# A graph attention layer: one-hots by edge made by comparison on VectorE, one-hots by node made two slots ahead

## The edit

VectorE compares each edge's own node number with a row of 64 numbers and writes the one-hots by edge into one of three buffers, in the slot in which they are summed. TensorE makes the one-hots by node alone, for the step two slots ahead, and ScalarE copies them to one of four buffers. The buffers lie in `x_first`, which is no longer needed then. `neg_rel` becomes `rel`, with the sign turned.

```diff
-        hots = sb("hots", [P, 2, 2, QUAD * W])
+        NHOT, EHOT = 4, 3
+        near_hots, edge_hots = after_first[:, 0:NHOT], after_first[:, NHOT:NHOT + EHOT]
...
                         if b >= HELD and t == t0 + 1:
-                            pool.wait_ge(s_matched, HOTS_TO[slot_of(q - AHEAD)])
+                            pool.wait_ge(s_matched, q - AHEAD + 2)
...
-            def copy_hots(v):
-                act.wait_ge(s_matched, HOTS_TO[v])
-                if steps_to(v - 1) >= 1:
-                    act.wait_ge(s_byedge, steps_to(v - 1))
-                if steps_to(v - 2 - SLOT - LAG) >= 1:
-                    act.wait_ge(s_summed, steps_to(v - 2 - SLOT - LAG))
...
-                    one = act.activation(hots[:, v % 2, :, :].rearrange("p k n -> p (k n)"), ps_t[:, :], ACT.Relu, bias=1.0)
...
+            def copy_hots(q):
+                b, g = STEPS[q]
+                n = (STEP[b][g][1] - STEP[b][g][0]) * W
+                act.wait_ge(s_matched, q + 1)
+                if q >= NHOT:
+                    act.wait_ge(s_byedge, q - NHOT + 1)
+                act.activation(near_hots[:, q % NHOT, 0:n], ps_t[:, 0:n], ACT.Relu, bias=1.0).then_inc(s_copied, 1)
...
+            def hots_by_edge(q):
+                b, g = STEPS[q]
+                t0, t1 = STEP[b][g]
+                pairs = (t1 - t0) // 2
+                if q >= EHOT:
+                    dve.wait_ge(s_summed, q - EHOT + 1)
+                dve.tensor_tensor(
+                    edge_hots[:, q % EHOT, 0:pairs * P].rearrange("p (k j n) -> p k j n", j=2, n=W),
+                    iota_n[:, 0:W].rearrange("p (a b n) -> p a b n", a=1, b=1).to_broadcast([P, pairs, 2, W]),
+                    rel[:, columns(b, 0, TILES[b])].rearrange("p (j t a) -> p t j a", j=2, a=1)[:, t0 // 2:t1 // 2]
+                    .to_broadcast([P, pairs, 2, W]), ALU.is_equal)
...
                     if step_in(v - SLOT - LAG) is not None:
+                        hots_by_edge(step_in(v - SLOT - LAG))
                         weigh(step_in(v - SLOT - LAG))
...
-                    for k in range((t1 - t0) // 2):
-                        one = pe.matmul(ps_t[:, QUAD * W + k * P:QUAD * W + (k + 1) * P],
-                                        codes[:, b % CBUF, t0 * W + k * P:t0 * W + (k + 1) * P], node_code[:, :],
-                                        start=True, stop=True)
...
+            def match(q):
+                b, g = STEPS[q]
+                t0, t1 = STEP[b][g]
+                if q >= 1:
+                    pe.wait_ge(s_copied, q)
+                if g == 0:
+                    pe.wait_ge(s_code[b % CBUF], 32 * (b // CBUF + 1))
+                pe.matmul(ps_t[:, 0:(t1 - t0) * W], node_code[:, :], codes[:, b % CBUF, t0 * W:t1 * W],
+                          start=True, stop=True).then_inc(s_matched, 1)
...
             def sum_step(v):
-                pe.wait_ge(s_copied, HOTS_TO[v - 1])
                 pe.wait_ge(s_beside, q + 1)
                 pe.wait_ge(s_weighted, q + 1)
...
-                match(-1)
+                match(0)
+                match(1)
...
-                    if v in HOTS_TO:
-                        match(v)
+                    if step_in(v + 2) is not None:
+                        match(step_in(v + 2))
```

More of the change, by code:

```diff
@@ L131, in graph_attention @@
         src_i = sb("src_i", [P, NT], I32)
-        neg_rel = sb("neg_rel", [P, NT])
+        rel = sb("rel", [P, NT])
         base_bc = sb("base_bc", [P, NH])
@@ L193, in graph_attention @@
         chk_f = chk[:, NT + 1:2 * NT + 1]
+        assert (NHOT + EHOT) * QUAD * W <= T * D
+        after_first = x_first[:, :, :].rearrange("p t d -> p (t d)").rearrange("p (i n) -> p i n", n=QUAD * W)
+        near_hots, edge_hots = after_first[:, 0:NHOT], after_first[:, NHOT:NHOT + EHOT]
         row_less = run_max[0:ROWS, 13:15]
-        dst_i = neg_rel[:, :].bitcast(I32)
+        dst_i = rel[:, :].bitcast(I32)
         ends_dst = in_kv(ENDS, 2, 24, SEQ + 1).bitcast(I32)
@@ L353, in step_in @@
             return FIRST[b] + g if 0 <= b < NB and g < GS[b] else None
-        def slot_of(q):
-            b, g = STEPS[q]
-            return b * SLOT + g
         def chain(v, offset):
@@ L372, in graph_attention @@
         SLOTS = range(SLOT * (NB + 2) + LAG + 9)
[L374 to L383, removed]
         def after(engine, name, semaphore, value):
@@ L418, in load_codes @@
                 if b >= CBUF:
-                    last = (b - CBUF) * SLOT + GS[b - CBUF] - 1
-                    sync.wait_ge(s_matched, HOTS_TO[last + SLOT + LAG])
+                    sync.wait_ge(s_matched, FIRST[b - CBUF + 1])
                 n = HALF[b] * P
@@ L602, in _ @@
                 act.copy(xt_first[:, g % 2, :], ps_a[g % 2][:, 0:QUAD * P]).then_inc(s_xtcopied, 1)
-            def copy_hots(v):
-                act.wait_ge(s_matched, HOTS_TO[v])
-                if steps_to(v - 1) >= 1:
-                    act.wait_ge(s_byedge, steps_to(v - 1))
-                if steps_to(v - 2 - SLOT - LAG) >= 1:
-                    act.wait_ge(s_summed, steps_to(v - 2 - SLOT - LAG))
-                sizes = [0 if q is None else (STEP[STEPS[q][0]][STEPS[q][1]][1] - STEP[STEPS[q][0]][STEPS[q][1]][0]) * W
-                         for q in hots_in(v)]
-                if sizes == [QUAD * W] * 2:
-                    one = act.activation(hots[:, v % 2, :, :].rearrange("p k n -> p (k n)"), ps_t[:, :], ACT.Relu, bias=1.0)
[L614 to L619, removed]
+            def copy_hots(q):
[5 more added lines that the diff above has]
+                act.activation(near_hots[:, q % NHOT, 0:n], ps_t[:, 0:n], ACT.Relu, bias=1.0).then_inc(s_copied, 1)
             def copy_terms(b):
@@ L680, in _ @@
                     copy_q(b)
-                copy_hots(-1)
-                for v in SLOTS:
-                    if v in HOTS_TO:
-                        copy_hots(v)
+                for v in range(-2, SLOTS[-1]):
+                    if step_in(v + 2) is not None:
+                        copy_hots(step_in(v + 2))
                     if chain(v, 4) is not None:
@@ L822, in _ @@
             one = dve.tensor_tensor(
-                neg_rel[:, 0:n].rearrange("p (i t) -> p i t", t=HALF[0]),
-                base_bc[:, 0:full].rearrange("p (i a) -> p i a", a=1).to_broadcast([P, full, HALF[0]]),
-                dst_i[:, 0:n].rearrange("p (i t) -> p i t", t=HALF[0]), ALU.subtract)
+                rel[:, 0:n].rearrange("p (i t) -> p i t", t=HALF[0]),
+                dst_i[:, 0:n].rearrange("p (i t) -> p i t", t=HALF[0]),
+                base_bc[:, 0:full].rearrange("p (i a) -> p i a", a=1).to_broadcast([P, full, HALF[0]]), ALU.subtract)
             for i in range(full, NH):
@@ L828, in _ @@
                 own = columns(b, j * HALF[b], (j + 1) * HALF[b])
-                one = dve.tensor_scalar(neg_rel[:, own], dst_i[:, own], -1.0, base_bc[:, i:i + 1], ALU.mult, ALU.add)
+                one = dve.tensor_scalar(rel[:, own], dst_i[:, own], base_bc[:, i:i + 1], None, ALU.subtract)
             one.then_inc(s_win, 1)
@@ L877, in runs_of_dst @@
                 n, half = TILES[b], HALF[b]
-                d = neg_rel[:, columns(b, 0, n)]
+                d = rel[:, columns(b, 0, n)]
                 if b >= 1:
@@ L1199, in _ @@
             pe.wait_ge(s_wrest, 112 + 32 * EGROUPS)
[L1201 to L1210, removed]
-                                    start=True, stop=True)
-                if byedge is not None:
-                    b, g = STEPS[byedge]
-                    t0, t1 = STEP[b][g]
-                    for k in range((t1 - t0) // 2):
-                        one = pe.matmul(ps_t[:, QUAD * W + k * P:QUAD * W + (k + 1) * P],
-                                        codes[:, b % CBUF, t0 * W + k * P:t0 * W + (k + 1) * P], node_code[:, :],
-                                        start=True, stop=True)
-                one.then_inc(s_matched, 1)
+            def match(q):
[7 more added lines that the diff above has]
+                          start=True, stop=True).then_inc(s_matched, 1)
             def spread_q(v):
@@ L1225, in spread_q @@
                 pe.wait_ge(s_qcopied, b + 1)
-                pe.wait_ge(s_copied, HOTS_TO[v - 1])
+                pe.wait_ge(s_copied, q + 1)
                 if q >= 2:
@@ L1229, in spread_q @@
                 for k in range((t1 - t0) // 2):
-                    one = pe.matmul(ps_q[q % 2][:, k * 2 * D:(k + 1) * 2 * D], hots[:, (v - 1) % 2, 0, k * P:(k + 1) * P],
+                    one = pe.matmul(ps_q[q % 2][:, k * 2 * D:(k + 1) * 2 * D], near_hots[:, q % NHOT, k * P:(k + 1) * P],
                                     q_blk[:, b % QBUF, :], start=True, stop=True)
@@ L1265, in sum_step @@
                 for k in range((t1 - t0) // 2):
-                    one = pe.matmul(sums(b), hots[:, (v - 1) % 2, 1, k * P:(k + 1) * P],
+                    one = pe.matmul(sums(b), edge_hots[:, q % EHOT, k * P:(k + 1) * P],
```

## The computation

```python
# 6250 nodes of 128 features, 200000 edges sorted by target, 8 heads of 16
q, k, v = (x @ Wq + bq, x @ Wk + bk, x @ Wv + bv)
scores = sum(q[dst] * k[src], by head) * 16 ** -0.5 + (edge_attr_64 @ We + be)
e = exp(scores - segment_max(scores, dst)[dst])
probs = e / (segment_sum(e, dst) + 1e-10)[dst]
agg = segment_sum(probs * v[src], dst)
out = layernorm(x + agg @ Wo + bo)
```

## Where the time went without the edit

| | |
|---|---|
| time, median of 3 | 2024.04 us (2020.06 to 2025.88) |
| span of the profiled execution | 2449.4 us |
| TensorE (PE) busy in the profile | 1545.6 us, 63% |
| VectorE (DVE) | 1370.8 us, 56% |
| ScalarE (ACT) | 454.6 us, 19% |
| GpSimd (POOL) | 1496.0 us, 61% |
| gathers (L523), mean of one | 1536, 954 ns |
| chain that ended last | PE 40%, issue 25%, unknown 14%, DVE 10%, POOL 9% |

### Profiler output for the unedited kernel

One profiled execution on the slowest core, in us unless ns is written; L12 is line 12 of the kernel. 1 busy time (PEld: TensorE's weight loads), 2 busy tenths in 40 slices (PEclk: granted clock), 3 DMA queues, 4 the chain that ended last, 5 costly groups with the idle time before them and its releaser, 6 DMA issues.

```text
span 2449.4 us, 25231 instructions
## 1 busy us (share of the span) xinstructions
PE 1545.6 (63%) x6655; PEld 1051.5 (43%) x6655; DVE 1370.8 (56%) x3214; ACT 454.6 (19%) x1496; POOL 1496.0 (61%) x1572
## 2 busy tenths in 40 slices
PE   5354576657665757566656666566766666666566
PEld 4233454435343434444444444344444444444344
DVE  4254575656555655555655656555555555556556
ACT  1011121212121211111111212111211212111112
POOL 4736546666666666666666666666666666666661
PEclk7677788868778777877887887877878778788878
DMA  6423334343334334343434343434334343434331
GB/s 248 160 84 105 94 101 130 107 123 115 118 117 130 109 108 130 107 131 108 129 108 128 111 129 108 128 108 125 112 113 127 110 128 111 126 111 127 108 106 31
DMA packets 115143, 288.11 MB, mean 118 GB/s; under 512 B 45909, under 2 KB 53856, under 8 KB 107960
## 3 DMA queue, kind: packets, MB, share of 16 engines
q0 software_dynamic: 74624, 203.26, 28.3%
q1 hardware_dynamic: 37628, 76.52, 9.4%
q10 hardware_dynamic: 2748, 6.69, 0.7%
HBM read 274.69 MB, written 11.67 MB: 117 GB/s over the span
## 4 chain that ended last, share of the span: by engine, by line
PE 40%; issue 25%; another core or an unknown queue 14%; DVE 10%; POOL 9%; DMA 1%; ACT 1%; DVEq 0%; ACTq 0%; POOLq 0%
PE ps_q L1230 14%; PE ps_a L1266 11%; POOL kv_buf L523 9%; PE ps_e L1242 2%; PE ps_t L1216 2%; PE ps_t L1210 2%; DVE prod L850 1%; DVE score L860 1%; DMA kv_buf<-kv_table,src_i 1%; PE ps_s L1294 1%; DVE wv L870 1%; PE ps_a L1319 1%; DVE run_fwd L912 1%; PE ps_a L1320 1%
## 5 line engine op out<-in xcount | busy, mean ns | idle before, releaser
L523 POOL DMA_INDIRECT kv_buf<-kv_table,src_i x1536 | 1465.6, 954 | 899.6 <-issue 407.5
L1230 PE MATMUL ps_q<-q_blk,hots 128*128 128x256 f32 x1564 | 566.4, 497 | 553.8 <-issue 553.6
L1230 PEld LDWEIGHTS ps_q<-q_blk,hots 128*128 128x128 f32 x1564 | 351.9, 246 | 677.7 <-issue 625.2
L1266 PE MATMUL ps_a<-wv,hots 128*128 128x272 f32 x1564 | 559.9, 490 | 8.5 <-issue 5.6
L613 ACT ACTIVATE hots<-ps_t 128x512 f32<-128x512 f32 x377 | 225.1, 597 | 1784.8 <-remote 1035.1
L850 DVE TENSOR_TENSOR prod<-ps_q,kv_buf 128x512 f32<-128x512 f32 (+1 forms) x392 | 268.7, 685 | 497.8 <-remote 322.7
L870 DVE TENSOR_TENSOR wv<-kv_buf,ps_w 128x512 f32<-128x512 f32 (+1 forms) x392 | 266.3, 679 | 238.8 <-remote 179.5
L1266 PEld LDWEIGHTS ps_a<-wv,hots 128*128 128x128 f32 x1564 | 335.4, 238 | 61.0 <-issue 10.4
L860 DVE TENSOR_REDUCE score<-prod 128x32 f32<-128x512 f32 (+1 forms) x392 | 267.2, 682 | 7.9 <-issue 0.2
L930 DVE TENSOR_TENSOR_SCAN ps_s<-seq_far,seq_left,ps_s 8x512 f32<-8x512 f32 x57 | 72.7, 1275 | 188.0 <-remote 155.0
L1309 PE MATMUL ps_a<-sums_sb,carry_from 128*1 128x136 f32 x112 | 28.0, 342 | 195.2 <-DVE sums_sb L982 154.8
(11 more groups left out here) (157 smaller groups left out, 1398.1 us busy)
## 6 DMA issues: line engine op xcount, KB each, us to landing
edge_f<-in_edge_blk SPq DMA_DIRECT2D x55, 1024.0 KB
kv_buf<-kv_table,src_i POOLq DMA_INDIRECT x1536
kv_table<-kv_buf ACTq DMA_DIRECT2D x12, 512.0 KB, 3.2
xt_blk<-in_x_t SPq DMA_DIRECT2D x114, 32.0 KB
out<-y_out SPq DMA_DIRECT2D x114, 32.0 KB
kv_buf<-in_x_perm SPq DMA_DIRECT2D x5, 512.0 KB
codes<-code_table SPq DMA_DIRECT2D x108, 10.5 KB
code_table<-kv_buf SPq DMA_DIRECT2D x1, 1344.0 KB
```

The lines of the kernel that those rows point to most:

```text
L523: pool.indirect_dma_start(kv_buf[:, b % NBUF, t, :], None, kv_table, bass.IndirectOffsetOnAxis(ap=src_i[:, column:column + 1], axis=0)).th ...
L1230: one = pe.matmul(ps_q[q % 2][:, k * 2 * D:(k + 1) * 2 * D], hots[:, (v - 1) % 2, 0, k * P:(k + 1) * P], q_blk[:, b % QBUF, :], start=True ...
L1266: one = pe.matmul(sums(b), hots[:, (v - 1) % 2, 1, k * P:(k + 1) * P], wv[:, q % 2, 2 * k:2 * k + 2, :].rearrange("p j w -> p (j w)"), sta ...
```

## Expected

The prediction took GpSimd's gathers, nearly always busy, to bound the kernel. From 2024 us it took 4 for the start, 3 for the last slots and 7 for stalls, giving 2010 us, range 1965 to 2036.

## Measured

New time over old: 1.0060, so slower.

The changed kernel takes 2033.5 us (2032.1 to 2038.3) against 2024.0 us before. The two medians lie 9.4 us apart; the ratio over all runs is 1.0060 with an interval of 1.0047 to 1.0072, which is 0.6% slower. The trace of before that the prediction read came from a disturbed execution of 2449.4 us; the experiments brought one of the same kernel with a span of 2023.7 us, as long as its timed runs, and all numbers of before from here on are from that one, called undisturbed.

What follows compares the result with a forecast made beforehand.

Steps and rivals of the forecast that it cites:

- GpSimd is nearly always busy: Gathers on GpSimd in the timed, unprofiled runs: hardly any idle time, with a gather near 1.2 us.
- the sum of 2063 us: Whole profiled execution: 1920 us of gathers, 64 ahead, 35 waiting for the first weigh, 44 behind; above the 2024 timed.
- Almost all of the 165 us of VectorE lies beside the gathers: VectorE in each slot: 392 comparisons of 0.42 us add 165 us, yet 3.3 + 0.4 us stays under 4.8.
- The circle at the start gives 4 us: First slots: the 1.73 us circle of spread, match and copy becomes TensorE's 1.4 us; 12 slots x 0.3 = 4 us gained.
- The last slots gain 3 us: Last 12 slots: a shorter TensorE turn may gain about 3 us.
- 7 us from stalls caught up sooner: Stalls with TensorE late: caught up 0.3 us a slot sooner, late ScalarE no longer holding the next spread; 7 us allowed.
- The strongest way to the other side: Slots with scans: comparison delays spread and sum 0.4 us, two late slots a block reach GpSimd's gate; 2047 us; slower 0.19.

## Afterwards

### Why the prediction was wrong

Forecast were 2010 us, in a range of 1965 to 2036, with faster as the likeliest; measured were 2033.5 us against 2024.0, slower by 0.6% (ratio 1.0060, interval 1.0047 to 1.0072). The time lies inside the range, the direction is wrong. In what follows the kernel before is read from a trace of 2023.7 us, as long as its timed runs; the prediction had one of 2449.4 us.

**The main cause.** The comparison on VectorE takes both of its operands from SBUF, and a gather on GpSimd that starts while such a comparison has just begun is held up until the comparison has ended. GpSimd's 1536 gathers, 1.25 us apart with no slack between, set the length of this kernel, so each delay adds to the time. In the changed kernel 26 gathers started in the first 0.21 us of a comparison; 23 of them took over 1.0 us instead of 0.95, and all 23 ended 0.81 to 0.83 us after the comparison's end. With nothing changed but that the comparison reads its row of 64 numbers from PSUM (and waits for a block's weights, which are written in the same bank), the kernel took 2026.5 us instead of 2033.5: 7.0 of the 9.4 us came back, the comparison stayed at 0.41 us, VectorE at 1494 us busy (1496 in the changed kernel), and the gathers' busy time fell from 1467.3 to 1460.7 us, which is what it is with nearly all comparisons left out. With every comparison made twice the kernel took 2074.7 us when both operands came from SBUF and 2028.3 us when one came from PSUM. The Trainium skill, in "SBUF — State Buffer", section "Who interferes with whom", says that a VectorE instruction with two SBUF inputs contends with a GpSimd instruction that reads SBUF, because its second input comes through the shared read interface. With that the traces agree: of the gathers that started from 0.15 us before to 0.2 us after the start of a comparison, 29 of 91 took over 1.0 us with two SBUF operands, none of 84 with one.

**"GpSimd is nearly always busy", right.** In the trace of 2023.7 us gathers follow each other at 0.30 us, but for one wait of 3.6 us near the end. The inference beside it, that the timed runs come out at 2024 us because the gathers there must be nearer 1.2 us apart, was wrong: the interval is 1.25 us in an execution of 2023.7 us too. What was too long in the sum of 2063 us was the 64 us before the first gather (42.7 in the trace of 2023.7 us) and the 35 us of waiting for the first weighing of V (none). Both were read from the execution that was a fifth longer than the timed ones.

**"Almost all of the 165 us of VectorE lies beside the gathers", the step that failed.** The prediction put 392 comparisons of 0.42 us on VectorE (they took 0.41 each) and nothing for them in its sum; they cost 11.9 us, as the kernel that leaves out all but the first three took 2021.6 us. VectorE's filling up is not what costs: 250 us more of it, with every comparison doubled and one operand in PSUM, came to a ratio of 1.0042, less than the 1.0060 of the change with 125 us more. What the step left out is that the two engines are not independent. It treated an instruction on an engine with slack as free, and did not ask where its operands come from. Of the 11.9 us, 7.0 are by the operand and about 5 otherwise, mainly behind the last gather. The trace that the prediction had could have raised the question: beside three operations of the scans that read both operands from SBUF, 6 of 18 gathers took over 1.0 us, and beside the multiplications with one operand in PSUM none of 207.

**"The circle at the start gives 4 us", wrong.** The prediction took the chain of spread, match and copy in the first slots to be on the path. In the trace of 2023.7 us and in that of the changed kernel no gap between gathers there is longer than the usual 0.3 us, so a faster start of the loop has no way to the end of the kernel.

**"The last slots gain 3 us", wrong in sign.** The prediction expected the end, where no gather is left, to be quicker by TensorE's shorter turn. From the last gather's start to the end it took 48.8 us in place of 45.8. VectorE has more to do there (30.4 us busy against 27.0), and TensorE's granted clock was 0.71 in place of 0.77. With the comparisons of the last three blocks left out this stretch was 46.4 us at a clock of 0.70, with nearly all left out 42.9 us at 0.85, with the same work in both. So against the kernel without comparisons 2.4 us go with the ten comparisons there and 3.5 with the clock; these are single traces, and why the clock differs is open. The whole kernel took 2031.8 us with the last blocks' comparisons left out, 1.6 us less, with intervals that overlap.

**"7 us from stalls caught up sooner", wrong.** The long stalls of all engines belonged to the execution of 2449.4 us. In the one of 2023.7 us GpSimd waited beyond the usual 0.30 us only at its gate near the end, 3.3 us more than usual before and 5.6 after. There was next to nothing to catch up. All the gains of the change together, seen when the comparisons are left out, are a ratio of 0.9993 (0.9984 to 1.0002), against the 14 us that were forecast.

**The strongest way to the other side, 2047 us through later spreads and sums at GpSimd's gates.** The side was right and the mechanism wrong in the main: of the 23 us that it asked from the gates (57 blocks at 0.4 us), some 2 us came, all at the one wait near the end (3.6 us before, 5.5 and 0.7 after).

### What to carry to other kernels

When the engine that sets the pace is GpSimd issuing gathers, ask of every instruction that moves to VectorE not only how long it is but whether it takes two tensor operands from SBUF; one operand in PSUM made the same 0.41 us instruction free for the gathers here, and 7.0 us of the kernel's time came back. Before pricing waits, compare the span of the profiled execution with the timed runs. Here they differed by a fifth: the durations on GpSimd and VectorE held (a gather 954 ns in both traces, VectorE busy 1371 and 1372 us), those on TensorE were somewhat too long (the product by edge 252 ns against 232, at a clock of 0.79 against 0.84), and waits and stretches were wrong by tens of microseconds. Freeing 115 us on an engine that is not the bottleneck was worth nothing here, and the 125 us added to another were not free, because it shares something with the engine that is.

### What the runs showed of the hardware

- A gather can be held up by a VectorE instruction although neither waits for the other's result: 0.95 us alone, up to 1.31 us beside a single comparison of 0.41 us with two SBUF operands, and no more than 0.96 us when a comparison with one operand in PSUM began near it.
- A delayed gather ends a fixed time after the instruction that delayed it: 0.81 to 0.83 us after the comparison's end in all 23 cases of the changed kernel that began under one and took over 1.0 us. In the kernel before it is 0.82 us after the end of the scans' operation.
- Only a gather that starts in the comparison's first 0.21 us or shortly before it is held up: 23 of the 26 that started in these 0.21 us took over 1.0 us, and the 61 that started later under a comparison 0.985 us at most.
- It is not a matter of the comparison: beside operations of the scans with two operands from SBUF 15 of 52 gathers of the kernel before took over 1.0 us, beside multiplications with one operand in PSUM none of 106.
- The effect does not grow in proportion: against the same kernels with the row in PSUM, 392 comparisons put 6.6 us on the gathers (1467.3 - 1460.7), 784 in pairs put 46.6 us on them (1505.3 - 1458.7).
- With 12% fewer matmuls on TensorE and the comparisons on VectorE, TensorE's mean granted clock was 0.817 instead of 0.84 and the matmuls of the spread took 447 ns instead of 431, and TensorE's busy time fell by 14 us and not by 116. With the comparisons left out as well the clock was 0.84 again and the spread took 432 ns. Even then TensorE's busy time fell by only 55 us (1372.0 - 1316.8).
